# Three of six stores of the hidden rows are issued from the next block's DMA queue program

## The diff under test

SyncE's loop in the linear attention issues three stores instead of six, each followed by a load. The other three are the first thing that SyncE issues in the mixture's block, ahead of the loads of the biases. The order of all transfers in the queue is the same. They need no wait of their own there: the barrier between the blocks stands behind the last addition to h.

```diff
@@ linear_attention, SyncE
             load_weights(0)
-            for n in range(NT // 4):
+            for n in range(GT // 4):
                 sp.wait_ge(h_ok, 4 * n + 4)
-                sp.dma_start(h_dram[:, 4 * n:4 * n + 4, :], h[:, 4 * n:4 * n + 4, :]).then_inc(h_stored[4 * n // GT], 16)
-                if n < WPARTS - 1:
-                    load_weights(n + 1)
+                sp.dma_start(h_dram[:, 4 * n:4 * n + 4, :], h[:, 4 * n:4 * n + 4, :]).then_inc(h_stored[0], 16)
+                load_weights(n + 1)
             sp.wait_ge(zeroed, 16 * len(to_zero))
@@ module level
 WPARTS, WSPLIT = 4, 8
+assert WPARTS == GT // 4 + 1
@@ recursive_mixture, SyncE
         @block.sync
         def _(sp):
+            for n in range(GT // 4, NT // 4):
+                sp.dma_start(h_dram[:, 4 * n:4 * n + 4, :], h[:, 4 * n:4 * n + 4, :]).then_inc(h_stored[1], 16)
             sp.dma_start(b1[:], io["mo_b1"]).then_inc(bias_loaded, 16)
             sp.dma_start(b2[:], io["mo_b2"].broadcast_to([WIN, EXPERTS, D])).then_inc(bias_loaded, 16)
```

## What the kernel has to compute

```python
h = h + _L0_attn_ref(_layernorm(h), ...)          # linear attention
h = h + _L0_ffn_ref(_layernorm(h), ...)           # recursive mixture
...
def _more_forward(x, Wg, bg, W1, b1, W2, b2):
    cur = x
    for r in range(R):                            # R = 4
        logits = cur @ Wg[r] + bg[r]
        vals, idx = top_k(logits, 2)
        ...                                       # two of four experts, weighed
        cur = cur + out
    return cur
```

## Baseline

| what | before |
|---|---|
| median of three runs | 2343.01 us |
| the profiled execution, its own time | 2344.04 us |
| its span in the trace | 2342.2 us |
| TensorE busy | 1985.2 us (85%) |
| VectorE busy | 1463.3 us (62%) |
| ScalarE busy | 1020.9 us (44%) |
| mean granted TensorE clock | 0.953 of full |
| DMA over the whole span | 73 GB/s |

### Its profile

How to read it: one execution, slowest core, us unless ns; L and a number is a source line. 1 busy time by engine, 2 the same in 40 slices (tenths; PEclk the granted TensorE clock), 3 DMA queues, 4 the chain that set the end, 5 groups by cost and what they waited for, 6 DMA issues and landing times. The chain is left out here.

```text
span 2342.2 us, 48778 instructions
## 1 busy us (share of the span) xinstructions
PE 1985.2 (85%) x15564; PEld 1774.0 (76%) x15565; DVE 1463.3 (62%) x3350; ACT 1020.9 (44%) x2249; POOL 763.5 (33%) x586
## 2 busy tenths in 40 slices
PE   3048892299999998999999999999978895899898
PEld 2045482299999998999998999999965663789754
DVE  8985786157675774775765757757738775453322
ACT  1023363155555554555554555555543441453232
POOL 7001100404435523634453255246025000236133
PEclk9998995599999999999999999999989997899999
DMA  3003631212323322323232233233231000015232
GB/s 78 4 2 129 168 128 75 63 37 75 84 66 89 82 58 75 92 60 80 76 85 68 64 89 82 59 80 89 83 110 38 1 1 1 5 26 196 102 117 81
DMA packets 166152, 169.82 MB, mean 73 GB/s; under 512 B 72476, under 2 KB 149124, under 8 KB 164636
## 3 DMA queue, kind: packets, MB, share of 16 engines
q1 hardware_dynamic: 87260, 113.08, 15.6%
q0 software_dynamic: 78656, 53.66, 9.8%
HBM read 91.56 MB, written 75.65 MB: 71 GB/s over the span
## 5 line engine op out<-in xcount | busy, mean ns | idle before, releaser
L1215 PE MATMUL mo_ps<-mo_x_part,mo_staged 128*128 128x256 f32 x3840 | 497.8, 279 | 16.5 <-issue 9.0
L1331 ACT ACTIVATE mo_g<-mo_ps,mo_bias 128x256 f32<-128x256 f32 (+1 forms) x896 | 348.6, 440 | 313.3 <-PE mo_ps L1215 169.3
L1215 PEld LDWEIGHTS mo_ps<-mo_x_part,mo_staged 128*128 128x128 f32 x3840 | 466.9, 189 | 21.0 <-issue 14.3
L1241 PE MATMUL mo_ps<-mo_w_hi,mo_g_hi 128*128 x1536 | 451.6, 294 | 4.7 <-DVE mo_g_lo L1562 4.0
L1135 POOL DMA_INDIRECT mx_sorted<-h,mo_place x192 | 269.5, 1404 | 558.4 <-issue 451.4
L1241 PE MATMUL mo_ps<-mo_w_hi,mo_g_lo 128*128 x1536 | 434.2, 283 | 0.0
L1241 PE MATMUL mo_ps<-mo_w_lo,mo_g_hi 128*128 x1536 | 434.1, 283 | 0.0
L1339 ACT CAST mo_g_hi<-mo_g 128x512 fp32r<-128x512 f32 (+1 forms) x448 | 250.8, 560 | 284.4 <-PE mo_ps L1241 280.1
L1147 POOL DMA_INDIRECT mo_y_rows<-my_sorted,mo_place x168 | 253.4, 1508 | 282.6 <-issue 261.0
L1562 DVE TENSOR_TENSOR mo_g_lo<-mo_g,mo_g_hi 128x512 fp32r<-128x512 f32 (+1 forms) x448 | 272.4, 608 | 77.9 <-ACT mo_g_hi L1339 77.8
L1241 PEld LDWEIGHTS mo_ps<-mo_w_hi,mo_g_hi 128*128 128x128 f32 x1536 | 292.8, 191 | 9.2 <-issue 6.8
(11 more groups left out here) (413 smaller groups left out, 3479.8 us busy)
## 6 DMA issues: line engine op xcount, KB each, us to landing
mo_x<-mx_sorted SPq DMA_DIRECT2D x80, 256.0 KB, 3.2
my_sorted<-mo_y SPq DMA_DIRECT2D x80, 256.0 KB, 3.3
mo_w_lo<-in_mo_w_dram SPq DMA_DIRECT2D x4, 2048.0 KB, 18.0
mx_sorted<-la_zeros SPq DMA_DIRECT2D x2, 3072.0 KB, 15.2
x_sorted<-la_zeros SPq DMA_DIRECT2D x1, 4626.0 KB, 38.1
ex_x<-x_sorted SPq DMA_DIRECT2D x36, 128.5 KB, 2.2
h_sorted<-la_zeros SPq DMA_DIRECT2D x1, 4608.0 KB, 40.5
ex_h_rows<-h_sorted SPq DMA_DIRECT2D x36, 128.0 KB, 2.0
```

The lines of the kernel that those rows point to most:

```text
L1215: mm = pe.matmul(ps[:, HID + p % 2, PAIR * c:PAIR * c + PAIR], staged[:, p % 2, part, a, 128 * c:128 * c + 128], x_part[:, s, xs, a, :], s ...
L1241: mm = pe.matmul(ps[:, y_bank(u, v), 0:D], gs[:, p % 2, at:at + WIN], w2[part][:, ds(e, 1), PIECE_F * p + c, :].rearrange("p o d -> p (o d)"),
L1331: out = nc.scalar.activation(g[:, p % 2, width * c:width * c + width], ps[:, HID + p % 2, at + width * c:at + width * c + width], ACT.Gelu ...
```

## Forecast, written ahead of the run

The prediction took SyncE's queue to set the time between the two blocks, then the third store's landing. Gains of 7.3 and 0.7 us made 8 us, to 2335.2 us, between 2329.5 and 2339.0.

## On the chip

Change in run time: -0.31%.

The changed kernel takes 2336.81 us (median of 11 runs, 2334.43 to 2340.76); the kernel before takes 2343.77 us in the same number of runs (2341.16 to 2347.82). The ratio is 0.9969, with a 95% interval of 0.9960 to 0.9978. The kernel is faster by 7.0 us.

A forecast was written before the change was run, and what follows sets the result against it.

The forecast's parts named there:

- The hold of SyncE bounds the barrier: Between attention and mixture: without SyncE's hold in the last three stores, the barrier opens 1.5 us behind VectorE's end, at 356.6.
- The third store bounds what follows: At the mixture's start: VectorE may overwrite h's first half only once the third store lands, at about 365.3 us.
- the first term: At the mixture's start: VectorE starts on the first half of h at 365.3 us, 7.3 us earlier than before.
- The second term: In the mixture's block: VectorE's wait of 0.7 us at the last part of the weights goes too.
- two alternatives for the third store: Stores landed by 359 us: gain 13.2 us, time 2330; all three ending only at 372: gain near zero.
- Its way to slower: Long matmul stage: lower TensorE clock, 0.5% costing 7.5 us, ends at 2350 if the gain is absorbed; slower had chance 0.02.
- The sum: Whole kernel: the experts' matmuls and all behind them move by 8 us, to 2335.

## Looking back

### Why the prediction was right, and by how much its terms were off

The main cause of the measured 7.0 us: in the kernel before, SyncE was held in the issue of stores until 368.3 us, and a barrier made all engines wait for it 14.7 us; the change lets the barrier open 1.3 us behind the last work. VectorE may overwrite the first half of h only when the third of the six stores has landed, and it now waits 7.1 us for that, so that about half of the barrier's gain is kept. With each store split into 96 and 15 partitions and left where it had been, the barrier's wait was 2.0 us and the kernel took 2329.65 us, 14.3 us less than before: the hold came from the shape of the stores. The late third store came from the shape together with the order: with the change it was cured by splitting the stores (2330.64 us, no wait), and all but 1.48 us of the wait by issuing the third store ahead of the third load of weights, with the shape as it was (2331.25 us).

**The hold of SyncE bounds the barrier.** The prediction took the 14.7 us of standing still as SyncE's, because its last issue ended at 368.3 and VectorE began at 369.8. It forecast an opening 1.5 us behind VectorE's end; 1.31 was measured.

**The third store bounds what follows.** The prediction read a DMA share of 0.20 at 81 GB/s as stores of 111 partitions on three engines, and set the third store's landing ahead of the last load's by what three engines need for their 3/16 of a 2 MB load (4.9 us). It held: in the changed kernel the last load landed at 372.2 and VectorE's wait for the store ended at 367.5, 4.8 us earlier. With the change and each store split into 96 and 15 partitions the busy share rose from 0.19 to 0.92 and the wait vanished, so few engines were the limit. With the change and the third store issued ahead of the third load the wait fell by 5.6 us, so the store had stood behind that load. The Trainium skill, "DMA: Bandwidth & Descriptors", section "Why a DMA increments its semaphore by 16 and not by 1", says that a transfer runs on the largest number of engines up to 16 that divides the size of the outermost dimension on both of its sides; worked out by that rule, 111 = 3 x 37 gives 3, 96 gives 16 and 15 gives 15. The traces agree for 111 partitions, with 0.19 of 16 engines (3.0), and with more engines after the split, at a share of 0.92; no run shows the 15 partitions by themselves. The same page, section "Queues, rings and completion order", says that on each engine descriptors are consumed in the order of the ring; the 4.8 and 5.6 us above agree with it.

**The size of the first term.** The prediction forecast h to be normalised 7.3 us earlier, at 365.3. Counted from the end of the attention the start moved from 17.5 us (372.64 - 355.12) to 11.2 us (367.47 - 356.29), 6.3 us earlier, so the term was 1.0 us too large. It leaned on the landing time of the last load, which was carried over as 27.7 us and measured 28.6 in the changed kernel: 0.9 of the 1.0 us. Why it landed later is open. In the trace's own time the start was at 367.5, because in that execution the attention itself ended 1.2 us later, ahead of anything the change touches.

**The second term.** The 0.7 us that VectorE waited at the last part of the weights went, as forecast: from h to the first scatter the time fell from 32.1 to 31.4 us. The loads came in time, as forecast too: the last weights landed at 372.2 us and the eight parts ran without a gap; the biases landed by 390.8 (issued at 376.42, 14.4 us to landing) and are first read at 399.3.

**What did not happen.** The prediction had two alternatives for the third store, and both fell: it had not landed by 359, which would have given 2330, and it was not as late as 372, which would have given nothing. Its way to slower, a lower clock over the long stage of matmuls, isn't seen: from 1000 to 1300 us the granted clock is 0.99 in both kernels. The sum was 8 us with 7.0 measured, and the time 2335.2 with 2336.8; 0.8 us of that distance is that the kernel before was itself measured at 2343.8 in the longer series and not at 2343.0.

### What to carry to other kernels

A queue engine that is held in an issue is invisible in the busy shares, yet a barrier makes every engine pay for it: look at the durations of the last issues in front of each barrier. A move of work past a barrier is worth the distance to the next limit, not the length of the wait that it removes, so look for the transfer that the next block waits for before counting the gain. And a DMA share of 0.2 with a flat 80 GB/s was here the sign of a transfer on few engines: mend the shape of the access (here 111 partitions as 96 and 15) first. That alone gave 14.3 us where the move gave 7.0, and the move then added nothing that the medians show. The order of the issues is the other way: the move with the third store ahead of the third load gave 12.7 us (2343.93 to 2331.25) with the shape left as it was.

### What the runs showed of the hardware that was not expected

Two smaller transfers held the issuing engine for less time than one: with the change, the three moved stores took 13.2 us of SyncE whole and 3.5 us as six parts. The duration of an issue does not tell how large the transfer is, either. The first three stores of 444 KB were issued in 0.24 to 0.26 us each; the three moved ones, of the same size, took 0.24, 3.3 and 9.5 us, one behind the other, and the fifth and sixth in the kernel before 8.1 and 9.6 us. In these rows it grew with the transfers that had been issued and had not landed. The fifth and sixth store in the kernel before, and the sixth in the changed one:

```profile
350.64 17.67 SPq L644 DMA_DIRECT2D h_rows<-h  x2
360.89 9.49 SPq L1080 DMA_DIRECT2D h_rows<-h  x1
```

The loads of 2 MB use more than the three engines (the fastest landed after 7.1 us, an estimate of 295 GB/s against 81), and they suffered with them: the last one took 28.6 us to land with whole stores around it, and no load took more than 14.9 us with split stores:

```profile
DMA to landing us min/median/max: 7.1/12.3/14.9
```

That row is of the weights' tile in the changed kernel with split stores. Executions also differ ahead of any edit: the first load of the weights, up to which all six kernels are the same, was issued between 319.1 and 323.0 us in their traces, which is why stretches were compared from the end of the attention and not from the start of the span.
